# Streaming gate and dispatch, and experts that normalise, finish and scatter their own rows, in a graph and expert kernel

## The edit

Gate and dispatch become one stage, `route`, that streams eight batches of 7, 14 (six times) and 7 tiles. For each tile ScalarE forms the relu, VectorE adds x into a row of 260 columns (256 of x, then weight, mean, 1/deviation and the node's number) and takes the statistics; TensorE turns the row as it is and multiplies it with weights whose column means have been subtracted, so that only the factor 1/deviation is left to apply. Expert, place and slot are found batch by batch (`choose` and `give_slots`, with the counts carried over), one batch behind the adds; GpSimd scatters the 260-column rows to their slots in DRAM. SyncE loads x in whole batches (two buffers) and stores x + gnn of each batch to `out` (three row buffers). The experts load the wide rows (four buffers, one for each block of an expert), normalise them on VectorE, and after the second product scale them by the weight (ScalarE), test them, replace what isn't finite, add x and scatter the rows by node number to `out`. `combine` and the DRAM array of results are gone. The zeros that fill the slot rows beforehand are 260 wide and hold an out-of-range node number, so that empty slots are not written. The SyncE and TensorE programs of `route` are not shown below.

```diff
+        self.slot_row = self.dim + 4
...
-        zeros = sb("zeros", [P, 2, z.dim])
+        zeros = sb("zeros", [P, 2, z.slot_row])
...
+def route(nc, z, x, gate_w, gate_b, T, D, acc, out):
...
+    TR, XR, RR = 3, 4, 3
+    sizes = [U] + [2 * U] * ((NT - 2 * U) // (2 * U)) + [U]
+    assert sum(sizes) == NT and z.last_rows < P
+    firsts = [sum(sizes[0:b]) for b in range(len(sizes))]
+    NB = len(sizes)
+    WEIGHT, MEAN, RSTD, ID = range(z.dim, R)
...
+            for u in range(sizes[0]):
+                relu(0, u)
+            for b in range(NB):
+                k = sizes[b]
+                more = sizes[b + 1] if b < last else 0
+                for u in range(max(k, more)):
+                    if u < k:
+                        copy(firsts[b] + u)
+                    if u < more:
+                        relu(b + 1, u)
+                    if u == k // 2 and b > 0:
+                        exps(b - 1)
+                deviations(b)
+            exps(last)
...
+            def add(b, u):
+                if u == 0:
+                    v.wait_ge(x_loaded[b % 2], 16 * uses(b, 2) + 16 * (b == last))
+                v.wait_ge(relu_ready, firsts[b] + u + 1)
+                row = rows[b % RR][:, u, 0:z.dim]
+                nc.vector.tensor_tensor(row, row, xb[b % 2][:, u, :], ALU.add).then_inc(x1_ready, 1)
+            def statistics(b, u):
+                v.wait_ge(x1_ready, firsts[b] + u + 1)
+                if u == 0 and b > 0:
+                    v.wait_ge(mv_ready, firsts[b])
+                nc.vector.bn_stats(stats[:, u, :], rows[b % RR][:, u, 0:z.dim]).then_inc(stats_ready, 1)
+            def gather_statistics(b, u):
+                v.wait_ge(stats_ready, firsts[b] + u + 1)
+                nc.vector.bn_aggr(rows[b % RR][:, u, MEAN:MEAN + 2], stats[:, u, :]).then_inc(mv_ready, 1)
+            def hots(k):
+                return (hot_all[:, 0:E * (k + 1)].rearrange("p (e u) -> p e u", e=E),
+                        cum_all[:, 0:E * (k + 1)].rearrange("p (e u) -> p e u", e=E))
+            def choose(b):
+                k, row = sizes[b], rows[b % RR]
+                wide = lambda t: t.unsqueeze(2).to_broadcast([P, k, E])
+                lg, sh, ch = logits[:, 0:k, :], shifted[:, 0:k, :], choice[:, 0:k, :]
+                hot, cum = hots(k)
+                v.wait_ge(std_ready, b + 1)
+                nc.vector.reciprocal(row[:, 0:k, RSTD], std[:, 0:k]).then_inc(rstd_ready, 1)
+                v.wait_ge(rstd_ready, b + 1)
+                v.wait_ge(l_ready, end(b))
+                link(nc.vector.tensor_tensor(lg, psL[b % 2][:, 0:k * E].rearrange("p (u e) -> p u e", e=E),
+                                             wide(row[:, 0:k, RSTD]), ALU.mult))
+                nc.vector.tensor_tensor(lg, lg, gb[:, 0:k, :], ALU.add).then_inc(lg_ready, 1)
+                v.wait_ge(lg_ready, b + 1)
+                link(nc.vector.tensor_reduce(best[:, 0:k], lg, AX.X, ALU.max))
+                if b > 0:
+                    v.wait_ge(exp_ready, b)
+                nc.vector.tensor_tensor(sh, lg, wide(best[:, 0:k]), ALU.subtract).then_inc(shift_ready, 1)
+                v.wait_ge(shift_ready, b + 1)
+                link(nc.vector.scalar_tensor_tensor(out=ch, in0=sh, scalar=0.0, in1=share[:, 0:k, :],
+                                                    op0=ALU.not_equal, op1=ALU.add))
+                link(nc.vector.tensor_reduce(first_e[:, 0:k], ch, AX.X, ALU.min))
+                nc.vector.tensor_copy(hot[:, :, 0], carry[:])
+                link(nc.vector.tensor_tensor(hot[:, :, 1:k + 1].rearrange("p e u -> p u e"), share[:, 0:k, :],
+                                             wide(first_e[:, 0:k]), ALU.is_equal))
+                nc.vector.tensor_tensor_scan(cum_all[:, 0:E * (k + 1)], keep[k][:].rearrange("p e u -> p (e u)"),
+                                             hot_all[:, 0:E * (k + 1)], 0.0, ALU.mult, ALU.add).then_inc(hot_ready, 1)
+                v.wait_ge(hot_ready, b + 1)
+                link(nc.vector.tensor_copy(carry[:], cum[:, :, k]))
+            def give_slots(b):
+                k, row = sizes[b], rows[b % RR]
+                hot, cum = hots(k)
+                v.wait_ge(exp_ready, b + 1)
+                nc.vector.tensor_reduce(total[:, 0:k], exped[:, 0:k, :], AX.X, ALU.add).then_inc(routed, 1)
+                v.wait_ge(counted, b + 1)
+                link(nc.vector.tensor_tensor(picked[:, :, 0:k], psC[:, 0:E * k].rearrange("p (e u) -> p e u", e=E),
+                                             hot[:, :, 1:k + 1], ALU.mult))
+                nc.vector.reciprocal(row[:, 0:k, WEIGHT], total[:, 0:k])
+                link(nc.vector.tensor_reduce(place[:, 0:k], picked[:, :, 0:k].rearrange("p e u -> p u e"), AX.X, ALU.add))
+                nc.vector.tensor_scalar(over[:, 0:k], place[:, 0:k], z.capacity + 0.5, 1e6, ALU.is_gt, ALU.mult)
+                link(nc.vector.scalar_tensor_tensor(out=slot_f[:, 0:k], in0=first_e[:, 0:k], scalar=float(E * z.slots),
+                                                    in1=place[:, 0:k], op0=ALU.mult, op1=ALU.add))
+                nc.vector.scalar_tensor_tensor(out=slot[b % RR][:, 0:k], in0=over[:, 0:k], scalar=1.0,
+                                               in1=slot_f[:, 0:k], op0=ALU.subtract, op1=ALU.add).then_inc(slot_ready, 1)
+                v.wait_ge(slot_ready, b + 1)
+            nc.vector.tensor_scalar(tri[:], T["iota"][:, 0:P], T["part"][:, 0:1], None, ALU.is_ge)
+            for k in set(sizes):
+                link(nc.vector.memset(keep[k][:], 1.0))
+                nc.vector.memset(keep[k][:, :, 0:1], 0.0)
+                nc.vector.memset(share[:, :, e:e + 1], e / E)
+            link(nc.vector.memset(carry[:], 0.0))
+            v.wait_ge(w_summed, 1)
+            for k in range(K):
+                nc.vector.scalar_tensor_tensor(out=gwc[:, k, :], in0=psG[:, 0:E], scalar=-1.0 / z.dim, in1=gw[:, k, :],
+                                               op0=ALU.mult, op1=ALU.add).then_inc(w_centred, 1)
+            for b in range(NB):
+                k = sizes[b]
+                for u in range(k + 2):
+                    if u < k:
+                        add(b, u)
+                    if 0 < u <= k:
+                        statistics(b, u - 1)
+                    if u > 1:
+                        gather_statistics(b, u - 2)
+                    if b > 0 and u == k // 3:
+                        choose(b - 1)
+                    if b > 0 and u == k - 2:
+                        give_slots(b - 1)
+            choose(last)
+            give_slots(last)
...
+            for b in range(NB):
+                k, row = sizes[b], rows[b % RR]
+                if b >= RR:
+                    pool.wait_ge(sent[b % RR], sent_by(b - RR))
+                nc.gpsimd.iota(row[:, 0:k, ID].bitcast(I32), pattern=[[P, k]], base=firsts[b] * P,
+                               channel_multiplier=1).then_inc(id_ready, 1)
+                pool.wait_ge(id_ready, b + 1)
+                pool.wait_ge(slot_ready, b + 1)
+                for u in range(k):
+                    pool.indirect_dma_start(D["buf"][:, :], bass.IndirectOffsetOnAxis(slot[b % RR][:, u:u + 1], 0),
+                                            row[:, u, :], None, bounds_check=E * z.slots - 1, oob_is_err=False)\
+                        .then_inc(sent[b % RR], 16)
+            for i in range(RR):
+                pool.wait_ge(sent[i], sent_by(max(range(i, NB, RR))))
...
-        xs = [sb(f"slot_rows{i}", [P, TB, z.dim]) for i in range(2)]
+        xs = [sb(f"slot_rows{b}", [P, TB, R]) for b in range(NB)]
+        xn = sb("slot_xn", [P, TB, z.dim])
...
-        ys = [sb(f"slot_y{j}", [P, TB // 2, z.dim]) for j in range(2)]
+        ty, low, side, res = (sb(name, [P, TB, z.dim]) for name in ("slot_y", "y_low", "y_side", "y_res"))
+        finite = sb("y_finite", [P, TB, z.dim], I32)
+        total = [sb(f"slot_out{i}", [P, TB, z.dim]) for i in range(2)]
...
-                i2 = (i * NB + b) % 2
-                if not (first and i * NB + b < 2):
-                    sp.wait_ge(x_turned, (number(m, i, b) - 1) * K1)
-                sp.dma_start(xs[i2][:], D["buf"][ds(number(m, i, b) * z.block, z.block), :]
-                             .rearrange("(t p) n -> p t n", p=P)).then_inc(x_loaded[i2], 16)
+                if not (first and i == 0):
+                    sp.wait_ge(y_saved[b % 2], 16 * TB * (NB // 2 * (2 * m + i - 1) + b // 2 + 1))
+                sp.dma_start(xs[b][:], D["buf"][ds(number(m, i, b) * z.block, z.block), :]
+                             .rearrange("(t p) n -> p t n", p=P)).then_inc(x_loaded[b], 16)
...
+                pe.wait_ge(xn_ready, (blk + 1) * TB)
...
-                        op = nc.tensor.transpose(psT[k % 2][:, t * P:(t + 1) * P], xs[i2][:, t, k * P:(k + 1) * P],
+                        op = nc.tensor.transpose(psT[k % 2][:, t * P:(t + 1) * P], xn[:, t, k * P:(k + 1) * P],
...
-                    pe.wait_ge(y_copied, blk * 2)
```

(89 more changed lines are left out.)

## The computation

```python
x = x + gnn(layernorm(x), edges)                 # relu of the softmax-weighted sums
h = layernorm(x)
probs = softmax(h @ gate_w + gate_b)
idx = argmax(probs); prb = probs[idx]
pos = (cumsum(one_hot, axis=0) * one_hot).sum(-1) - 1
kept = pos < C
buf = zeros((E, C, D)).at[idx, where(kept, pos, C)].set(h, mode='drop')
hmid = relu(einsum('ecd,edf->ecf', buf, w1) + b1)
ybuf = einsum('ecf,efd->ecd', hmid, w2) + b2
y = ybuf[idx, minimum(pos, C - 1)] * (prb * kept)
out = x + nan_to_num(y, nan=0.0, posinf=1e4, neginf=-1e4)
```

## Baseline

| | us |
|---|---|
| median of 3 runs | 3617.58 (3614.93 to 3621.16) |
| the profiled execution's own time | 3619.29 |
| its span in the profile | 3617.6 |
| PE busy | 2530.7 (70%) |
| DVE busy | 2182.1 (60%) |
| ACT busy | 1911.8 (53%) |
| POOL busy | 1910.2 (53%) |

### One profiled run, no edit

The page is one execution under the profiler, slowest core; times in us unless marked ns, Lnnn a source line. Parts: engine busy times, 40 slices in busy tenths (PEclk is TensorE's granted clock), DMA queues, the critical chain, the costliest instruction groups (busy, mean ns, idle before and its releaser), DMA issues. The chain is left out here.

```text
span 3617.6 us, 60841 instructions
## 1 busy us (share of the span) xinstructions
PE 2530.7 (70%) x8999; PEld 1688.8 (47%) x8999; DVE 2182.1 (60%) x10315; ACT 1911.8 (53%) x5026; POOL 1910.2 (53%) x1977
## 2 busy tenths in 40 slices
PE   6747777776767777767777677572079999999700
PEld 5623444343434344434434344462068888888600
DVE  6566666666666676666666675696434444444378
ACT  3555656565565666666655666561035444544444
POOL 3077777777777777777777777103700000000176
PEclk9967776777776776776667778655589999999955
DMA  6666665666666565656565554231222222221143
GB/s 193 175 180 171 172 172 165 175 170 171 174 165 179 166 180 165 177 154 165 153 162 156 155 142 107 71 89 50 81 82 65 65 71 71 65 65 59 36 131 121
DMA packets 429323, 476.07 MB, mean 132 GB/s; under 512 B 72836, under 2 KB 355006, under 8 KB 429080
## 3 DMA queue, kind: packets, MB, share of 16 engines
q0 software_dynamic: 95024, 260.48, 26.2%
q1 hardware_dynamic: 307075, 187.04, 17.8%
q10 hardware_dynamic: 26980, 26.23, 2.4%
HBM read 401.56 MB, written 77.24 MB: 132 GB/s over the span
## 5 line engine op out<-in xcount | busy, mean ns | idle before, releaser
L636 POOL DMA_INDIRECT gathered<-node_rows,chunk_src x1664 | 1590.5, 956 | 613.6 <-issue 461.8
L1025 PE MATMUL sums<-gathered,onehot 128*128 128x257 f32 x3328 | 1414.9, 551 | 478.1 <-DVE node_sums L878 202.6
L1025 PEld LDWEIGHTS sums<-gathered,onehot 128*128 128x128 f32 x3328 | 753.3, 261 | 957.2 <-issue 407.7
L955 ACT ACTIVATE onehot<-dist,prob,neg_prob 128x128 f32<-128x128 f32 x1664 | 805.8, 484 | 505.7 <-PE sums L1025 499.1
L878 DVE TENSOR_TENSOR node_sums<-sums,node_sums 128x257 f32 x1560 | 648.1, 415 | 65.4 <-DVE node_sums L878 34.5
L944 ACT ACTIVATE dist<-iota,neg_pos 128x128 f32<-128x128 f32 x1664 | 643.4, 387 | 8.2 <-issue 8.1
L1564 POOL DMA_DIRECT2D expert_out<-slot_y x64 | 45.6, 717 | 752.0 <-DVE slot_y L1535 727.8
L726 DVE CUSTOM_DVE_ANT_0 edge_rows<-edge_rows,we_attn 128x128 f32<-128x128 f32 x1568 | 433.0, 281 | 6.3 <-DMA edge_rows<-in_edge_attr 6.1
L1507 DVE TENSOR_TENSOR h_low<-h_raw,h_high 128x512 fp32r<-128x512 f32 x256 | 175.3, 690 | 426.2 <-ACT h_high L1480 426.2
L1477 ACT ACTIVATE h_raw<-exp_psH,b1s 128x512 f32<-128x512 f32 x256 | 176.5, 689 | 254.0 <-PE exp_psH L1430 228.4
L875 DVE SCALAR_TENSOR_TENSOR node_sums<-node_sums,factor,sums 128x257 f32 x104 | 50.1, 482 | 418.4 <-PE sums L1025 230.8
(11 more groups left out here) (224 smaller groups left out, 3178.4 us busy)
## 6 DMA issues: line engine op xcount, KB each, us to landing
edge_rows<-in_edge_attr SPq DMA_DIRECT2D x195, 512.0 KB
gathered<-node_rows,chunk_src POOLq DMA_INDIRECT x1664
expert_rows<-zeros SPq DMA_DIRECT2D x64, 256.0 KB
w_raw<-in_L_ffn_w SPq DMA_DIRECT2D x16, 1024.0 KB, 5.8
slot_rows<-expert_rows SPq DMA_DIRECT2D x32, 512.0 KB, 4.0
expert_out<-slot_y POOLq DMA_DIRECT2D x64, 256.0 KB, 2.8
gate_x<-in_x SPq DMA_DIRECT2D x97, 128.0 KB, 2.2
out<-out_row SPq DMA_DIRECT2D x97, 128.0 KB, 1.9
```

The costliest lines, as they stand in the source:

```text
L636: pool.indirect_dma_start(rows[i][:, g, 0:W], None, D["table"][:, :], bass.IndirectOffsetOnAxis(idx[i][:, g:g + 1], 0)).then_inc(gathered[ ...
L955: nc.scalar.activation(onehot[:, g % RING, :], dist[:, g % RING, :], ACT.Relu, scale=neg_prob[i][:, g:g + 1], bias=prob[i][:, g:g + 1]).th ...
L1025: nc.tensor.matmul(sums[g % RING][:, 0:S], onehot[:, g % RING, :], rows[i][:, g, 0:S], start=True, stop=True).then_inc(step_summed, 1)
```

## Timing with the edit

The kernel now needs 6.2% less time.

The changed kernel takes 3394.46 us (median of 4 runs, 3392.97 to 3394.76) against 3619.37 us for the kernel before in the same comparison: the ratio is 0.9379, with a 95% interval of 0.9363 to 0.9396. That is 225 us faster, and 9.5 us above the top of the forecast range. The profiled execution took 3392.97 us, its span is 3391.2 us.

What follows compares the result with a forecast made beforehand. The prediction took VectorE's work, hiding the scatters, to bound the merged stage and TensorE the experts stage. Its terms summed as 3617.6 - 125 - 180 + 25 = 3338 us, within 3290 to 3385.

Steps and rivals of the forecast that it cites:

- The last stage goes and about 180 us are gained: After the experts: the last stage, 190 us from 3427 to 3617.6, disappears; 180 us gained after the last block's finishing work.
- The finish of the last block: Behind the last expert block: scaling, tests, sum and four scatters, about 19 us, replace about 10 of copy, store, first gather.
- The finishing work fits beside TensorE, but the split of the next expert's weights comes too late: Experts stage: added VectorE 5.5 and ScalarE 3 us a block fit; 3 us stall at eight expert changes, 25 us lost.
- a cycle with the buffers in the experts stage: Experts stage: inserted VectorE and ScalarE work makes 32 blocks take 35 us each, not 24; kernel 3665 us; slower at 0.015.
- One stage hides the scatters under VectorE, and gate plus dispatch take 190 us instead of 315: Ahead of the experts: one streaming stage hides scatters under VectorE, 190 us instead of 315, 125 us gained.
- VectorE's instructions, 98 and 45 us: Merged stage: adds and statistics about 1 us a tile, 98 us; small dependent operations about 6 us a batch, 45 us.
- The entry was put at 10 us: Start of the merged stage: the first load adds 10 us.
- the forecast of 213 (338 - 125): Gate and dispatch merged into one streaming stage ahead of the experts: 125 us gained.
- 15 us for shared transfer queues: Merged stage: loads, stores and scatters share queues that were busy 0.32 and 0.29; an estimated 15 us added.

## Looking back

### Why the forecast of 3338 us had the right direction and was 56 us too low

The main cause of the 225 us is the removal of the last stage. It ran alone, behind everything: the kernel before takes 192.9 us less without it (3421.57 against 3614.49 us). The changed kernel does the same scaling, tests and sums inside the experts stage, where TensorE sets the pace, and pays 11.2 us for the last block. From the last hidden product to the end it takes 30.1 us where it took 214.4. The second cause is the merging of gate and dispatch: from the gate's first relu to the experts' first product 338.3 us became 274.2. The scatters now start at 2350.3 us, while VectorE's additions run to 2518.2, and the second normalisation of each tile is gone; no run tells these two apart. The experts stage gives 26.3 us back.

Step by step:

- *The last stage goes and about 180 us are gained: right.* Measured 184.3 us in the trace. The two times used, the last stage's first scaling of a result at 3427 and the end at 3617.6, bounded the stage well since nothing overlapped it: 190 us, and 192.9 with the stage left out. The finish of the last block was put at 9 us more than before and cost 11.2.
- *The finishing work fits beside TensorE, but the split of the next expert's weights comes too late, about 3 us at each expert change, 25 us in all: the cause was right, the closeness of the sum in part luck.* The hidden products spanned 784.7 us against 758.4, 26.3 more. Eight experts have seven changes and not eight, and at each TensorE waited 2.5 us for the low part of the weights, 17.7 us in all. The rest was not in the forecast: TensorE's work took 7.7 us more (766.1 us against 758.4), as its granted clock fell to 0.88 to 0.97 in five windows of 20 us at three of the seven waits. With VectorE's sum put after the split these waits were gone, the work took 759.7 us, the span fell to 763.0 us and the kernel by 19 us to 3375.56, with the same busy time of VectorE. So it was not the load on the engine, at some 125 of 200 us, but where in its queue the work stood.
- *As the way to a slower kernel the forecast named a cycle with the buffers in the experts stage, 35 us for each block instead of 24.* It did not come: TensorE was busy 766.1 of that stage's 784.7 us. A cycle with the buffers did come, but in the stage ahead of it, where none was looked for.
- *One stage hides the scatters under VectorE, and gate plus dispatch take 190 us instead of 315: this is the step that failed.* It took 248.5 us (2302.2 to the end of the last scatter, 2550.7). Missing was a wait through the buffers, which the sum put at nothing, and the entry was sized too small.
  - The forecast added up VectorE's instructions, 98 and 45 us, and took the buffers as deep enough. VectorE was busy for no more than 107.2 us of the 248.5, so its work was not undercounted; the buffers were too few. ScalarE may write batch b+1 only when the scatters of batch b-2 have landed, and these get their slots only late in VectorE's work on batch b-1. Behind that wait in ScalarE's queue stand the copies of batch b and the exponential of batch b-1, without which batch b-1 gets no slots and GpSimd has nothing to scatter. So each batch paid 18.2 us of scatters and, after them, the half batch up to the exponential: 31.9 us for one turn. ScalarE waited 65.4 us for scatters. With a fourth row buffer, and nothing else changed, that wait fell to 4.2 us, the stretch from the first relu to the experts' first product by 57.8 us, and the kernel by 54.7 us to 3339.77. The Trainium skill says in "PSUM — Partial Sum Buffer", section "Engine vs sequencer instructions", that ScalarE, VectorE and GpSimd queues are strict first-in first-out. The trace agrees: TensorE had turned two more tiles by 2384.2 us, and their copies, which stood behind the blocked relu, ran at 2397.20 and 2397.86.
  - The entry was put at 10 us and took 22.5, since the first addition now stands behind a product with the gate's weights, and that waits, by a semaphore that two loads share, for a bias load of 14 copies for each partition, 21.3 us for 56 KB. With one copy the load landed after 6.2 us, the stretch to the experts' first product was 15.3 us shorter and the kernel took 3381.78 us, 12.7 less. The Trainium skill states in "Perfetto Trace Analysis", section "DMA Optimizations", that small DMAs, under 2 KB, have a significant overhead for each transfer. Here it is the pieces within one transfer that cost, and the smallest most: 56 KB in pieces of 32 bytes took 21.3 us, four times as long as 896 KB in pieces of 1 KB, which are under 2 KB too.
  - With the fourth buffer and the short bias load together the stretch from the first relu to the experts' first product is 200.9 us, 73 us less than in the changed kernel and 12 less than the forecast of 213 (338 - 125), and the kernel takes 3322.7 us. Even then the scatters are not hidden under VectorE, as the forecast had it: from 2356.5 us on GpSimd waits no more than 0.3 us for another engine, its last 91 scatters take 124 of the 200.9 us, and they end the stage. VectorE is busy 114.7 us there, less than TensorE with 130.6, whose work the forecast left out of this stage.
- *15 us for shared transfer queues: too much, as far as the stores go.* With 12.8 MB of stores left out the stretch fell by 5.2 us and the kernel's time could not be told from the changed kernel's (3391.98 against 3394.46 us). What loads and scatters cost each other was not tried. This estimate and that of VectorE's work, both too high, hid part of the miss, which is luck.

What is not shown: the single cost of VectorE's 18 small operations for each batch was not measured by a run of its own. In the kernel with four row buffers GpSimd waited for slots only until 2370.3 us, so they were off the critical path from there on. Nor was it tried whether the exponential, moved ahead of the waiting relu in ScalarE's queue, gives what the fourth buffer gives.

### What to carry to other kernels

When stages are merged into a stream, the sum of the busiest engine's work is only a lower bound, and each engine's sum has to be made, that of the scatters too. For each buffer ring, write down which event frees it and where in its queue the waiting instruction stands; if work that leads to that very event stands behind it, the period is the length of the whole loop, and one more buffer can be worth more than work removed: here 57.8 us, where 12.8 MB of stores less gave 5.2. Count small loads at a stage's entry by their pieces and not by their bytes, and in a stage bound by TensorE place added work of other engines after what TensorE needs next.

### What the runs showed of the hardware

The granted clock of TensorE stayed at 0.50 (1.2 GHz of 2.4) in the merged stage from 2320 us on, even in the kernel with four row buffers, where the engine was busy 19.70 of 20 us in two windows on end. In the gate stage of the kernel before it was granted 0.59 with 15.04 of 20 us busy (2400 to 2420 us), and in the experts stage, busy without a gap, 1.00. Why the busier stage had the lower clock was not tried. In the changed kernel's experts stage three of seven waits of about 2.5 us were followed by a lower clock (0.91, 0.88 and 0.94 in the windows from 2860, 2960 and 3060 us), the other four were not (1.00). GpSimd started its scatters of 128 rows 1.28 us apart when it waited for nothing. ScalarE's change between square root and exponential showed as 16 table loads of 1.283 us in the merged stage, 20.5 us of its queue.
